# A windowed-attention and Fourier layer on eight cores: output projection in 64x64 tiles, V projected with its zeros, sums ahead of the transposes, a new order within the tick

## The edit

The output projection becomes eight matmuls of 64x64 tiles in place of two of 128x128. V is projected by 16 matmuls of 64x64 tiles with weights that hold zeros where the block-diagonal form needs them, so that a single copy on ScalarE replaces four. The sums of the probabilities are made ahead of the transposes. The banks are laid out anew: the V projection shares the two banks of Q and K; the second half of the transposes goes to the first score bank, the first half to a bank of its own; the values go to the second score bank; the outputs go to the upper part of the fourth score bank and of a fifth bank, which also holds the sums and the width modes. The waits and the order within the tick follow from that, on TensorE, ScalarE and VectorE.

```diff
-        v_diag = sb("v_diag", [P, NC, CH * 2, 2, 2, HD])
+        v_diag = sb("v_diag", [P, NC, 2, CH, 2, 2, HD])
...
-        w_v = sb("w_v", [P, P])
+        w_v = sb("w_v", [P, 2, 2, 2, HD])
...
-        qk_banks, score_banks = bank("qk_banks", 2), bank("score_banks", 4)
-        value_bank, v_bank = bank("value_bank"), bank("v_bank")
+        proj_banks, turn_bank = bank("proj_banks", 2), bank("turn_bank")
+        mixed_banks = bank("mixed_banks", 5)
+        score_banks, side = mixed_banks[:, 0:4 * 512], mixed_banks[:, 4 * 512:5 * 512]
+        sums, modes_out = side[:, 0:CH * N], side[:, 3 * P:4 * P]
+        value_out = score_banks[:, 512 + CH * N:2 * 512]
+        outs = mixed_banks[:].rearrange("p (b n) -> p b n", b=5)[:, 3:5, 2 * P:3 * P]
...
+        def before(s, c):
+
+            return (s, c - 1) if c else (s - 1, NC - 1)
+
+        def side_read(eng, s, c):
+
+            if live(s, -1, c - 4):
+                wait_item(eng, log_ok, s, -1, NC, c - 3)
+            if c in (2, 6) and live(s, -3):
+                wait_item(eng, y_ok, s, -3, 2, c // 4 + 1)
...
+            def project_out(s, c):
+                off, r = ended(c)
+                if not live(s, off):
+                    return
+
+                wait_item(pe, heads_ok, s, off, NC, NC)
+                wait_item(pe, x1_ok, s, off, PS, r)
+                side_read(pe, *before(s, c))
+                for i in range(2):
+                    for half in range(2):
+                        for ab in range(2):
+                            rows = slice(64 * ab, 64 * ab + 64)
+                            tok = heads[rows, (s + off) % 2, 2 * r + i].rearrange("p w j -> p (w j)")[:, 64 * half:64 * half + 64]
+                            last = nc.tensor.matmul(outs[64 * half:64 * half + 64, ab, C * i:C * i + C], tok,
+                                                    w_out[rows, C * ab:C * ab + C], start=True, stop=True)
+                last.then_inc(out_ps, 1)
...
-                            o = 512 * odd + P * i
-                            last = nc.tensor.matmul(qk_banks[to:to + 64, o:o + P], w_qk[rows, i, 64 * ab:64 * ab + 64],
+                            o = 512 * ab + P * i
+                            last = nc.tensor.matmul(proj_banks[to:to + 64, o:o + P], w_qk[rows, i, 64 * ab:64 * ab + 64],
...
-                for q in range(2):
-                    tok = xt[:, (s - 1) % XT, CH * c + 2 * q:CH * c + 2 * q + 2].rearrange("p w n -> p (w n)")
-                    last = nc.tensor.matmul(v_bank[:, (2 + q) * P:(3 + q) * P], tok, w_v[:], start=True, stop=True)
+                wait_item(pe, qk_ok, s, -1, NC, c)
+                for pair in range(CH):
+                    for h in range(2):
+                        for ab in range(2):
+                            rows, o = slice(64 * ab, 64 * ab + 64), 512 * ab + 2 * P + N * pair
+                            last = nc.tensor.matmul(proj_banks[64 * h:64 * h + 64, o:o + N], xt[rows, (s - 1) % XT, CH * c + pair, :],
+                                                    w_v[rows, h].rearrange("p g e k -> p (g e k)"), start=True, stop=True)
...
+            def residual_read(s, c):
+
+                off, r = ended(c)
+                if live(s, off):
+                    wait_item(pe, x1_ok, s, off, PS, r + 1)
+
+            def scores(s, c):
+                t = c - 2
                 if not live(s, -1, t):
                     return
 
+                residual_read(*before(s, c))
...
-                wait_item(pe, probs_ok, s, -1, NU, UN * (t - 1))
+                wait_item(pe, probs_ok[1], s, -1, NC, t - 1)
...
-                                to, o = 64 * (half ^ odd), 512 * (2 * half + g) + P * twin
+                                to, o = 64 * ab, 512 * (2 * half + g) + P * twin
...
+            def turn(s, t, u):
                 if not live(s, -1, t):
                     return
 
-                wait_item(pe, shift_ok, s, -1, 2 * NC, 2 * t + (3 if live(s, -1, t + 1) else 2))
+                if u == 1:
+                    wait_item(pe, shift_ok, s, -1, 2 * NC, 2 * t + (3 if live(s, -1, t + 1) else 2))
+                else:
+                    wait_item(pe, shift_ok, s, -1, 2 * NC, 2 * t + 1)
+                    wait_item(pe, probs_ok[0], s, -1, NC, t)
+                for twin in range(UP):
+                    for g in range(2):
+                        o = (2 * twin + g) * P
+                        last = nc.tensor.transpose((score_banks if u else turn_bank)[:, o:o + P],
+                                                   shifted[:, t % 2, u, g, twin].rearrange("p h n -> p (h n)"),
+                                                   ident[:])
+                last.then_inc(turn_ps[u], 1)
...
+            def denominators(s, t):
+                if not live(s, -1, t):
+                    return
+
                 for u in range(UN):
-                    wait_item(pe, probs_ok, s, -1, NU, UN * t + u - 1)
-                    for twin in range(UP):
-                        for g in range(2):
-                            o = 512 * u + (2 * twin + g) * P
-                            last = nc.tensor.transpose(score_banks[:, o:o + P],
-                                                       shifted[:, t % 2, u, g, twin].rearrange("p h n -> p (h n)"),
-                                                       ident[:])
-                    last.then_inc(turn_ps, 1)
-
-            def values(s, t):
-                if not live(s, -1, t):
-                    return
-
-                wait_item(pe, probs_ok, s, -1, NU, UN * t + UN)
-                wait_item(pe, vd_ok, s, -1, NC, t + 1)
-                wait_item(pe, heads_ok, s, -1, NC, t)
-
-                for pair in range(CH):
-                    for ab in range(2):
-                        for g in range(2):
-                            o = 64 * ab + 32 * g
-                            nc.tensor.matmul(value_bank[o:o + 32, pair * N:pair * N + N],
-                                             v_diag[:, t % NC, 2 * pair + g, ab].rearrange("p h k -> p (h k)"),
-                                             probs[:, t % 2, ab ^ (pair % 2), pair // 2, g, ab, :], start=True, stop=True)
+                    wait_item(pe, probs_ok[u], s, -1, NC, t + 1)
+                wait_item(pe, log_ok, s, -1, NC, t)
                 for ab in range(2):
                     for g in range(2):
                         o = 64 * ab + 32 * g
                         first = probs[:, t % 2, ab, 0, g, ab, :]
                         other = (1 - 2 * ab) * 4 * P
                         every = bass.AP(first.tensor, first.offset, [list(first.ap[0]), [2 * P, 2], [other, 2], [1, N]])
-                        last = nc.tensor.matmul(value_bank[o:o + 32, CH * N:2 * CH * N],
-                                                ones_diag[:].rearrange("p h k -> p (h k)"), every, start=True, stop=True)
+                        last = nc.tensor.matmul(sums[o:o + 32, :], ones_diag[:].rearrange("p h k -> p (h k)"), every,
+                                                start=True, stop=True)
+                last.then_inc(denom_ps, 1)
...
+                if live(s, -1, t + 2):
+                    wait_item(pe, shift_ok, s, -1, 2 * NC, 2 * t + 5)
...
             def tick(s, c):
-                scores(s, c - 2)
-                if c in (3, 7) and live(s, -3):
-
-                    wait_item(pe, y_ok, s, -3, 2, c // 4 + 1)
+                scores(s, c)
                 project_out(s, c)
                 project_v(s, c)
                 project_qk(s, c)
                 if c in (2, 6):
                     width_transform(s, c // 4)
-                turn(s, c - 3)
+                denominators(s, c - 4)
+                turn(s, c - 3, 1)
+                turn(s, c - 3, 0)
                 values(s, c - 4)
...
-                for odd in range(2):
-                    for h in range(2):
-                        src = v_bank[64 * odd:64 * odd + 64, 2 * P:4 * P].rearrange("p (q h m k) -> p q h m k", q=2, h=2, k=HD)
-                        dst = v_diag[64 * h:64 * h + 64, t % NC].rearrange("p (q o g) a h k -> p q o (g a) h k", q=2, o=2)
-                        last = nc.scalar.activation(dst[:, :, odd, :, h, :], src[:, :, h], ACT.Copy)
-                last.then_inc(vd_ok, 1)
+                nc.scalar.activation(v_diag[:, t % NC].rearrange("p b a g h k -> p b (a g h k)"), halves(2 * P, 4 * P),
+                                     ACT.Copy).then_inc(vd_ok, 1)
...
                 wait_item(act, y_ps, s, -3, 2, half + 1)
+                if live(s, -1, 4 * half - 2):
+                    wait_item(act, denom_ps, s, -1, NC, 4 * half - 1)
                 slot = (s - 3) % 2
                 if half == 0 and s >= 5:
                     act.wait_ge(y_stored[slot], (s - 3) // 2 * 64)
-                nc.scalar.activation(width_modes[:, slot, half], qk_banks[:, 2 * P:3 * P], ACT.Copy).then_inc(y_ok, 1)
```

(118 more changed lines are left out.)

22 lines of the change are left out of this document (8 added, 14 removed).

## The program it belongs to

```python
# layer 0: attention in 8x8 windows, 4 heads of 16 channels, then the residual
x = x + attention(_gn(x))      # _gn: group norm over pairs of channels
#   qkv = (x_windows + modulator) @ w_qkv.T + b_qkv
#   attn = softmax(q @ k.T)    # 64 x 64 for each window and head
#   out = (attn @ v) @ w_proj.T + b_proj
# layer 1: rfft2, 32 x 17 modes mixed over channels, irfft2, then the residual
x = x + spectral_conv(_gn(x))
```

## Baseline

| | |
|---|---|
| time, median of 3 runs | 2919.62 us (2906.36 to 2957.1) |
| profiled execution, slowest core's span | 2922.7 us (cores 2881.3 to 2922.7) |
| TensorE busy (weight loads beside it) | 2744.7 us, 94% (1942.9 us, 66%) |
| VectorE busy | 2015.1 us, 69% |
| ScalarE busy | 2067.2 us, 71% |
| GpSimd busy | 1551.2 us, 53% |
| 1500 to 2000 us: PE, DVE, ACT, POOL busy | 492.06, 357.90, 397.18, 322.70 us |
| 1500 to 2000 us: matmuls, granted clock | 11544, 1.00 |

### One profiled run, no edit

One profiled execution on the slowest core, in us unless ns is written; L12 is line 12 of the kernel. 1 busy time (PEld: TensorE's weight loads), 2 busy tenths in 40 slices (PEclk: granted clock), 3 DMA queues, 4 the chain that ended last, 5 costly groups with the idle time before them and its releaser, 6 DMA issues. The chain is left out here.

```text
span 2922.7 us, 137355 instructions; the slowest of 8 cores (2881.3 to 2922.7 us)
## 1 busy us (share of the span) xinstructions
PE 2744.7 (94%) x57862; PEld 1942.9 (66%) x57862; DVE 2015.1 (69%) x3384; ACT 2067.2 (71%) x5092; POOL 1551.2 (53%) x2052
## 2 busy tenths in 40 slices
PE   8886999999999999999999999999999999997993
PEld 1125777777777777777777777777777777775751
DVE  8984777777777677777677777777777777771272
ACT  5655788787878787877778777777888888871210
POOL 0003566666666666666666666666666666652000
PEclk9997999999999999999999999999999999996565
DMA  9993221111111111111112222222222222215699
GB/s 310 337 308 99 78 93 63 63 63 63 63 63 63 59 58 58 59 51 63 63 63 92 91 91 92 91 92 92 91 91 92 91 92 92 77 47 197 222 323 329
DMA packets 68405, 330.44 MB, mean 113 GB/s; under 512 B 26132, under 2 KB 27028, under 8 KB 31448
## 3 DMA queue, kind: packets, MB, share of 16 engines
q1 hardware_dynamic: 67800, 321.66, 32.5%
HBM read 254.26 MB, written 67.37 MB: 110 GB/s over the span
## 5 line engine op out<-in xcount | busy, mean ns | idle before, releaser
L745 DVE TENSOR_REDUCE peak<-score_banks 128x8 f32<-128x512 f32 x1024 | 703.0, 686 | 617.5 <-PE score_banks L539 617.5
L828 POOL TENSOR_SCALAR k_heads<-qk_sb,b_q,head_mask 128x256 f32<-128x256 f32 x1024 | 557.7, 554 | 627.0 <-ACT qk_sb L693 626.8
L749 DVE TENSOR_TENSOR shifted<-score_banks,peak 128x512 f32<-128x512 f32 x1024 | 708.0, 691 | 35.2
L693 ACT ACTIVATE qk_sb<-qk_banks,b_q 128x512 f32<-128x512 f32 x512 | 352.2, 688 | 433.6 <-PE qk_banks L510 430.9
L555 PE MATMUL score_banks<-ident,shifted 128*128 128x128 f32 x4096 | 563.1, 280 | 12.1 <-issue 7.3
L681 ACT ACTIVATE v_diag<-v_bank 64x128 f32<-64x128 f32 x2048 | 553.0, 270 | 18.1
L655 ACT ACTIVATE probs<-score_banks 128x512 f32<-128x512 f32 x1024 | 553.5, 596 | 14.3 <-PE score_banks L555 13.9
L555 PEld LDWEIGHTS score_banks<-ident,shifted 128*128 128x128 f32 x4096 | 440.0, 141 | 105.1 <-DVE shifted L749 70.2
L852 POOL TENSOR_TENSOR sum_sq<-sum_sq,sq 128x512 f32<-128x512 f32 x256 | 326.2, 1274 | 245.3 <-ACT sq L703 245.3
L861 POOL TENSOR_TENSOR shared<-shared,mod_cur 128x512 f32<-128x512 f32 x256 | 325.3, 1271 | 230.6 <-DVE sum_sq L808 230.6
L539 PEld LDWEIGHTS score_banks<-k_heads,qk_sb 32*64 32x64 f32 x16384 | 242.9, 131 | 237.8 <-issue 226.2
(11 more groups left out here) (122 smaller groups left out, 2295.7 us busy)
## 6 DMA issues: line engine op xcount, KB each, us to landing
p_x<-in_x SPq DMA_DIRECT2D x64, 1024.0 KB, 7.6
shared<-in_x_t SPq DMA_DIRECT2D x64, 1024.0 KB, 5.6
xs<-in_x SPq DMA_DIRECT2D x64, 1024.0 KB, 5.4
x<-xs SPq DMA_DIRECT2D x28, 1024.0 KB, 4.0
room<-in_w_mix SPq DMA_DIRECT2D x6, 2176.0 KB, 14.8
shared<-x SPq DMA_DIRECT2D x8, 1024.0 KB, 21.6
early_w<-x SPq DMA_DIRECT2D x8, 1024.0 KB, 16.6
room<-x SPq DMA_DIRECT2D x8, 1024.0 KB, 15.5
```

Source lines behind the costliest of these rows:

```text
L745: nc.vector.tensor_reduce(peak[:, t % 2, half], rows, axis=AX.X, op=ALU.max).then_inc(peak_ok, 1)
L749: nc.vector.tensor_tensor(shifted[:, t % 2, half].rearrange("p g w h n -> p g (w h) n"), rows, peak[:, t % 2, half].unsqueeze(3).to_broadc ...
L828: last = nc.gpsimd.tensor_scalar(k_heads[:, c % 4, :, :, h, :], qk_sb[:, c % 4, :, 1], b_q[:, 1:2], head_mask[:, h:h + 1], ALU.add, ALU.mult)
```

## Timing with the edit

The kernel now needs 8.6% more time.

The changed kernel took 3174.38 us (median of 4 runs, 3158.74 to 3197.18), 1.0864 times the kernel before (95% interval 1.0826 to 1.0902). That is slower, as forecast, but by some 250 us where 70 were forecast, and beyond the range of 2900 to 3065 us. In some runs half of the cores or all of them are slower at a lower granted clock; the ratios leave such runs out (here 3197.18 us), and so do the times of the experiments.

What follows compares the result with a forecast made beforehand. VectorE's loop through the residual was to bound plain ticks: 6 x 4.27 + 2 x 6.0 = 37.6 us plus 0.9 of stalls, 38.5 a strip, 1.1 more, times 64 strips 70 us: 2990 us, range 2900 to 3065.

Steps and rivals of the forecast that it cites:

- the direction: Whole kernel: slower by 70 us, with chance 0.60 of slower by over 2%.
- the eight ticks of a strip: One strip: six plain ticks of 4.27 us and two of 6.0 us make 37.6 us before stalls.
- the term that the prediction let shrink: Stalls beyond a strip's eight ticks: from 1.5 us to about 0.9 us.
- the step that failed: Stalls of a strip: TensorE's new slack hides some of the 1.5 us, leaving about 0.9 us.
- 28 more instructions: V on TensorE: as many columns streamed with 28 more instructions, 0.54 us becomes 0.5 to 0.75.
- The plain tick: Tick without the width transform: from 4.35 to about 4.27 us; TensorE's own part 4.1 to 4.35 us.
- VectorE's row of work that ends in the residual: Plain tick: next scores wait for the residual, closing a loop of 4.25 us from scores to scores.
- the hand-over to the scores: Plain tick, residual to next scores: passing the semaphore takes 0.15 us.
- The width ticks: Ticks 2 and 6: residual also waits for ScalarE's later copy of the width modes, 6.0 us instead of 4.95.
- The rival: Every tick: residual wait met sooner, shorter projection saves 0.2 us x 512, 2820 us; faster by over 2% had chance 0.12.

## Review

### Why the direction was right and the size wrong

**The main cause.** TensorE's instructions didn't come fast enough, at 40 more matmul instructions a tick, each with its load. From 300 to 2600 us TensorE's idle time with no releaser in the trace, named issue, was 196 us with the change and 37 us before. With V alone put back into two 128x128 matmuls a tick (without its zeros), and all banks, waits and orders of the change kept, it fell to 37 us and the kernel from 1.0864 to 1.0464 times the time before, although the undisturbed tick grew from 4.13 to 4.43 us, which by itself is worth some 150 us the other way (0.30 x 512). The strip loads have a part in it: with the change whole and these loads cut from 1024 to 16 KB, the issue time was 110 us and the kernel 1.0331 times.

**The sum of the loss**, over 384 plain ticks and 128 with the width transform. An undisturbed plain tick, one with no stall in it, went from 4.35 to 4.13 us: -84 us. An undisturbed width tick went from 5.04 to 5.58 us, 0.97 of it the wait for the residual: +69. The issue time, 196 us in 441 ticks less 37 us in 490, is +189. The clock averaged 0.976 from 250 to 2400 us where it had been 0.996; a stretch at half clock loses half its length, so that is 0.024 x 2650 less 0.004 x 2400, about +54 us over the pass (2650 us with the change, 2400 before), and since the rows are rounded to 0.01 it may be 13 us more or less. Together +228, against 252 between the two profiled spans. Some of the rest may be delays too short for the list of waits: from 1614.00 to 1614.83 us V's group took 0.83 us in place of 0.46, with no wait listed.

**The direction was right by luck.** The prediction had the kernel slower because the eight ticks of a strip would get longer: 6 x 4.27 + 2 x 6.0 = 37.6 us, 1.6 more than its count before. Undisturbed, the ticks got shorter: 6 x 4.13 + 2 x 5.58 = 35.9 us against 6 x 4.35 + 2 x 5.04 = 36.2, some 15 us less over 64 strips. With its own 0.9 us of stalls the prediction would then have said faster. The kernel was slower through the term that the prediction let shrink.

**The stalls: the step that failed.** The prediction took 1.5 us of stalls a strip from the kernel before and made 0.9 of it, since a slack of TensorE would hide some, and had no term for the clock. A strip took 8 x 5.21 = 41.7 us, not 38.5; its undisturbed ticks account for 35.9, so the stalls and the clock took some 5.8, over six times the 0.9. Slack does seem to hide some stalls: with the wait for the residual taken away they grew from 196 to 254 us. But the step asked only what slack hides, and not what the added instructions bring. The prediction had counted those of V ("28 more instructions") but only put them into the length of the group.

**Where the stalls come from.** The instruction queue's packets are 16 KB (10.27 MB in 627), and the growth of 160 packets is 2 x 20480 added TensorE instructions in blocks of 256. An undisturbed plain tick of the changed kernel uses 288 of them in 4.13 us, a block in 3.7 us. The packets came 4.1 us apart in the median (300 to 2600 us), and one distance in twenty was over 6.2 us. With the small loads the median was still 4.1, and one in twenty was over 4.9. In the kernel before a block lasts 5.4 us of an undisturbed tick (256 / 208 x 4.35), and the packets lay 5.2 us apart in the median. The stalls follow the packets: of the 196 us of issue time, 84% lies in stalls that ended 2.2 to 2.7 us after a packet had begun, a stretch that is about a ninth of the mean distance between packets, and of the 37 us before, 94%.

The Trainium skill ("Runtime: NRT & Kernel Launch", section "Instruction fetch mechanics") says that the sequencer refills its instruction memory by DMA in blocks of 16 KiB, or 256 instructions, and that the cost at a block's end is mostly hidden. This case's traces agree with the size of the block; the 196 us of issue time here are not hidden, and the measurement decides.

**The plain tick** was forecast to go from 4.35 to 4.27 us, bound by VectorE's row of work that ends in the residual. It became 4.13: VectorE started 0.80 us after the scores and ended 3.27 us later as reckoned, and the hand-over to the scores took 0.06 us, not 0.15. The output projection took 0.28 us (0.35 forecast), V 0.46 (0.5 to 0.75).

**The width ticks** were forecast to go from 4.95 to 6.0 us, since the residual waits for ScalarE's copy of the width modes, and that for an exponential. That wait came (0.97 us at its end), but the ticks were mis-sized: undisturbed they went from 5.04 to 5.58 us. The exponential started 3.63 us after the scores (1678.66 to 1682.29) and not 3.94, as TensorE's groups ahead of it were shorter than reckoned, and the rest took 1.95 us and not 2.06. As a cause the wait was worth little by itself. With that copy moved ahead of the exponential the wait vanished, the stalls grew from 196 to 254 us, and the kernel went only from 1.0864 to 1.0815 times, within the intervals. With V in two matmuls as well, the same edit brought 1.0464 to 1.0197. This fits a wait that is hidden behind a late instruction stream.

**The rival** of the prediction, that the residual is met sooner and the shorter projection shows as 0.2 us in every tick (2820 us), was right on the plain tick (0.22 us), and wrong on the width ticks and the kernel.

**What also hid in the change.** The output projection alone, put into the kernel before (with the banks of Q and K laid out for it), made it 1.0185 times as long (1.0132 to 1.0239). Its group and V's behind it went from 1.09 to 1.03 us together, its stalls from 37 to 82 us, and the clock from 0.99 and 1.00 to 0.98 and 0.99. The Trainium skill ("TensorEngine Tiling (Array Packing)", section "Key Properties") says that changing the tiling mode drains TensorE. The trace agrees in that groups next to another shape take longer: the 64x64 group costs 0.28 us from start to start ahead of another 64x64 group and 0.39 ahead of a 128x128 one, and V's 128x128 group 0.54 us behind its like and 0.64 behind a 64x64 one.

**What stays open.** Whether the stalls follow the number of instructions or how closely they lie was not tested by itself. The count alone doesn't order the runs: 124 pairs a tick with Q and K in pieces gave 49 us of issue time, 120 with the output projection in tiles 82 us, and 120 in the changed kernel with V in two matmuls 37 us, or 68 with the copy of the width modes moved too. With the output projection in tiles the short instructions of values, sums, scores and output stand in one row (88 matmul instructions and as many loads in 2.0 us); moving groups at the same count would tell, and no run did that. Nor was the kernel before run with small loads, so how much of the gain from them is the change's own is not known. How a stall lowers the clock was seen in single places and in the averages, and not isolated.

### What to carry to other kernels

When TensorE is cut into small tiles, count instructions as well as columns: tick length x 256 / (matmuls and loads of a tick) gives the time that an instruction block lasts, and where that comes near the spacing of the instruction queue's packets in the trace (here 3.7 us against 4.1 in the median), the saving turns into idle time named issue. Price a stall with the clock that it costs behind it, and price a tile shape together with its neighbours. A wait that the trace shows clearly may be worth nothing while another shortage stands behind it: take the shortage away first, then look at the wait again.

### What the runs showed of the hardware

- A kernel with a busier TensorE can be the faster one: 2776.8 us busy at 3057.6 us of span with V in two matmuls, 2710.1 us at 3174.8 with V in sixteen.
- Splitting a group of 64x128 matmuls into 64-column ones, with the same columns and the same tiles, cost 0.69 us in place of 0.59, though groups of the values with 64 columns in 128x32 tiles took 0.47.
- A stall of 2.38 us was followed by some 6.7 us at a granted clock of 0.50.
- Beside a single 1 MB load the instruction queue's packets lay about 7 us apart; over the pass, one distance in twenty was over 6.2 us with such loads and over 4.9 without them.
